# Experts stage of an audio tower: blocks of 500 tokens in four tiles instead of 374 in three, loops written out

### What is the reference?

```python
def _L0_ffn_ref(x, gate_w, gate_b, w1, b1, w2, b2, gamma, beta):
    gate_logits = x @ gate_w + gate_b                            # 64 -> 16
    topk_vals, topk_idx = jax.lax.top_k(gate_logits, 2)
    topk_w = jax.nn.softmax(topk_vals, axis=-1)
    h = relu(einsum('bsh,ehf->bsef', x, w1) + b1)                # 16 experts, 64 -> 128
    expert_out = einsum('bsef,efh->bseh', h, w2) + b2            # 128 -> 64
    sel = take_along_axis(expert_out, topk_idx[:, :, :, None], axis=2)
    moe = sum(topk_w[..., None] * sel, axis=2)
    y = x + moe
    return (y - mean(y)) / sqrt(var(y) + EPS) * gamma + beta
...
h = h + _L0_ffn_ref(_layernorm(h), ...)
```

### Which lines change?

- A block is 500 tokens in four full tiles of 125 (`TILES` = 4, `BLOCK` = 500). There are 24 blocks. The tokens are counted through, across the sequences, so `attended` and `out` are passed as rows. 24 x 500 is 32 more than 11968: the last block begins at row 11468 and computes the last 32 rows of the block before again.
- With full tiles a load is one DMA and a store is one DMA. The counts of `loaded` and `stored` go in steps of 16 per block instead of 32.
- The last store, whose first rows the store before it also writes, waits for that store.
- All products, copies and VectorE operations of a block grow by a third in columns (375 to 500) or in tiles (3 to 4). The steps, their order and the extents in `EXPERT` stay, but for the weights of load and store.
- `walk` is replaced in this stage by `walk_out`, which writes out all 29 iterations on every engine. The attention keeps `walk`.

```diff
-BLOCK = 2 * TOKENS
-TILES, TILE = 3, 125
-LAST_TILE = BLOCK - (TILES - 1) * TILE
+TILES, TILE = 4, 125
+BLOCK = TILES * TILE
+BLOCKS = -(-BATCH * TOKENS // BLOCK)
...
+def walk_out(chains, pieces, do):
+
+    order = chains_order(chains)
+    for i in range(pieces + len(chains) - 1):
+        for k, n in order:
+            if 0 <= i - k < pieces:
+                do(k, n, chains[k][n][0], i - k, (i - k) % RING, (i - k) // RING)
...
-    def parts(dram, blk):
-
-        full = (TILES - 1) * TILE
-        rows = dram[blk]
-        return rows[0:full, :].rearrange("(c p) e -> p c e", p=TILE), rows[full:BLOCK, :]
+    def rows_of(dram, blk):
+
+        first = min(blk * BLOCK, BATCH * TOKENS - BLOCK)
+        return dram[first:first + BLOCK, :].rearrange("(c p) e -> p c e", p=TILE)
...
-                first, last = parts(attended, blk)
-
                 if due(count := count_through(chains, 4, blk - RING)):
                     sp.wait_ge(finish_done, count)
-                sp.dma_start(hx[:, place, 0:TILES - 1, :], first).then_inc(loaded[place], 16)
-                sp.dma_start(hx[0:LAST_TILE, place, TILES - 1, :], last).then_inc(loaded[place], 16)
+                sp.dma_start(hx[:, place, :, :], rows_of(attended, blk)).then_inc(loaded[place], 16)
             elif name == "store":
-                first, last = parts(out, blk)
                 sp.wait_ge(finish_done, count_through(chains, 4, blk))
-                sp.dma_start(first, result[:, place, 0:TILES - 1, :]).then_inc(stored[place], 16)
-                sp.dma_start(last, result[0:LAST_TILE, place, TILES - 1, :]).then_inc(stored[place], 16)
-
-        walk(sp, chains, blocks, do)
+                if blk == blocks - 1:
+                    sp.wait_ge(stored[(blk - 1) % RING], 16 * ((blk - 1) // RING + 1))
+                sp.dma_start(rows_of(out, blk), result[:, place, :, :]).then_inc(stored[place], 16)
+
+        walk_out(chains, blocks, do)
...
-        walk(act, chains, blocks, do)
+        walk_out(chains, blocks, do)
...
-                    dve.wait_ge(loaded[place], 32 * turn + 32)
+                    dve.wait_ge(loaded[place], 16 * turn + 16)
...
-        experts(nc, ctx, ffn, attended.rearrange("(n b) l e -> n (b l) e", b=2),
-                out.rearrange("(n b) l e -> n (b l) e", b=2))
+        experts(nc, ctx, ffn, attended.rearrange("n l e -> (n l) e"),
+                out.rearrange("n l e -> (n l) e"))
```

More of the change, by code:

```diff
@@ L927 @@
 EXPERT = [in_turn(chain) for chain in [
-    [("load", 32, 2.3)],
+    [("load", 16, 2.3)],
     NORMALISE + [("turn", 1, 0.9), ("turned", 1, 0.7)],
@@ L937 @@
     + NORMALISE + [("gamma", 1, 0.4), ("beta", 1, 0.4), ("sum", 1, 0.4)],
-    [("store", 32, 2.3)]]]
+    [("store", 16, 2.3)]]]
 def chain_length(chain):
@@ L1472, in experts @@
     chains = EXPERT
-    blocks = BATCH * TOKENS // BLOCK
+    blocks = BLOCKS
     wide = [TILE, TILES, EXPERTS]
@@ L1500, in do @@
             if name == "load":
-                first, last = parts(attended, blk)
                 if due(count := count_through(chains, 4, blk - RING)):
                     sp.wait_ge(finish_done, count)
-                sp.dma_start(hx[:, place, 0:TILES - 1, :], first).then_inc(loaded[place], 16)
-                sp.dma_start(hx[0:LAST_TILE, place, TILES - 1, :], last).then_inc(loaded[place], 16)
+                sp.dma_start(hx[:, place, :, :], rows_of(attended, blk)).then_inc(loaded[place], 16)
             elif name == "store":
-                first, last = parts(out, blk)
                 sp.wait_ge(finish_done, count_through(chains, 4, blk))
-                sp.dma_start(first, result[:, place, 0:TILES - 1, :]).then_inc(stored[place], 16)
-                sp.dma_start(last, result[0:LAST_TILE, place, TILES - 1, :]).then_inc(stored[place], 16)
-        walk(sp, chains, blocks, do)
+                if blk == blocks - 1:
+                    sp.wait_ge(stored[(blk - 1) % RING], 16 * ((blk - 1) // RING + 1))
+                sp.dma_start(rows_of(out, blk), result[:, place, :, :]).then_inc(stored[place], 16)
+        walk_out(chains, blocks, do)
         for place in range(RING):
-            sp.wait_ge(stored[place], 32 * blocks // RING)
+            sp.wait_ge(stored[place], 16 * blocks // RING)
     @block.scalar
@@ L1659, in do @@
                 dve.wait_ge(finish_done, before)
-                if n == first_of_finish and due(32 * turn):
-                    dve.wait_ge(stored[place], 32 * turn)
+                if n == first_of_finish and due(16 * turn):
+                    dve.wait_ge(stored[place], 16 * turn)
                 normalise_step(dve, name, before, finish_done, total[:, place, :, :], result[:, place, :, :],
@@ L1675, in do @@
                    .then_inc(finish_done, 1)
-        walk(dve, chains, blocks, do)
+        walk_out(chains, blocks, do)
     @block.gpsimd
@@ L1691, in do @@
                 pool.tensor_tensor(root[:, 1, :], root[:, 1, :], power[:, :], ALU.pow).then_inc(finish_done, 1)
-        walk(pool, chains, blocks, do)
+        walk_out(chains, blocks, do)
     @block.tensor
@@ L1779, in do @@
                 last.then_inc(finish_done, 1)
-        walk(pe, chains, blocks, do)
+        walk_out(chains, blocks, do)
 def ssm_attention_experts_kernel(nc, x, ssm, att, ffn, out):
```

### Where does the old version spend its time?

How to read it: one execution, slowest core, us unless ns; L and a number is a source line. 1 busy time by engine, 2 the same in 40 slices (tenths; PEclk the granted TensorE clock), 3 DMA queues, 4 the chain that set the end, 5 groups by cost and what they waited for, 6 DMA issues and landing times. The chain is left out here.

```text
span 8685.3 us, 130398 instructions
## 1 busy us (share of the span) xinstructions
PE 6235.8 (72%) x43472; PEld 2525.8 (29%) x43472; DVE 7254.0 (84%) x7069; ACT 5481.4 (63%) x11398; POOL 6265.9 (72%) x4108
## 2 busy tenths in 40 slices
PE   5677667777777677777777676777777577768888
PEld 1222222222222222222222222222222245543333
DVE  6798888888888899988888898988888588865555
ACT  4576666666666677766666776766666455543333
POOL 4798888888888888888888888888888445530000
PEclk7788888788878888877888888888787699989999
DMA  4788888788888888888888888888887444430000
GB/s 159 244 277 270 269 267 268 265 274 271 273 268 268 267 286 279 279 268 264 269 267 267 274 279 270 278 271 269 267 271 271 152 122 127 131 98 7 7 7 7
DMA packets 979396, 1937.89 MB, mean 223 GB/s; under 512 B 583764, under 2 KB 666901, under 8 KB 978821
## 3 DMA queue, kind: packets, MB, share of 16 engines
q1 hardware_dynamic: 930500, 1918.43, 67.5%
q10 hardware_dynamic: 48320, 12.29, 0.9%
HBM read 1459.60 MB, written 438.45 MB: 219 GB/s over the span
## 5 line engine op out<-in xcount | busy, mean ns | idle before, releaser
L699 DVE TENSOR_TENSOR_SCAN h<-ps_d,b_x 128x750 f32<-128x750 f32 (+1 forms) x3584 | 5876.7, 1700 | 724.0 <-ACT ps_d L607 432.9
L607 ACT ACTIVATE ps_d<-ps_d,decay 128x750 f32<-128x750 f32 (+2 forms) x6144 | 3497.6, 630 | 1964.9 <-PE ps_d L824 1864.2
L736 POOL TENSOR_TENSOR b_x<-b_x,b_in 128x750 f32<-128x750 f32 x2048 | 3288.1, 1650 | 341.4 <-ACT c_out L593 189.1
L824 PE MATMUL ps_d<-stack,pick 128*128 128x238 bf16 (+6 forms) x9728 | 2109.6, 328 | 1304.2 <-DVE h L699 1230.5
L739 POOL TENSOR_TENSOR b_x<-b_x,b_in 128x750 f32<-128x750 f32 (+1 forms) x1536 | 2475.9, 1644 | 776.0 <-DMA b_x<-u_rows 766.7
L853 PE MATMUL ps_y<-h,c_out 128*32 128x256 f32 x21504 | 1899.9, 439 | 252.6 <-ACT y_sb L625 241.7
L824 PEld LDWEIGHTS ps_d<-stack,pick 128*128 128x128 bf16 x9728 | 751.7, 105 | 2963.1 <-DVE h L699 2313.3
L625 ACT ACTIVATE y_sb<-ps_y 128x512 f32<-128x512 f32 (+1 forms) x1408 | 838.3, 595 | 124.1 <-PE ps_y L853 117.3
L853 PEld LDWEIGHTS ps_y<-h,c_out 128*32 128x32 f32 x21504 | 485.9, 116 | 1046.5 <-ACT y_sb L625 510.2
L1688 POOL TENSOR_TENSOR root_ffn<-root_ffn,power_ffn 125x3 f32<-125x3 f32 x32 | 27.3, 852 | 706.5 <-DVE root_ffn L1001 706.5
L1651 DVE TENSOR_TENSOR weighted<-ps_m,active 128x375 f32<-128x375 f32 x512 | 257.6, 545 | 299.9 <-ACT active L1533 296.6
(11 more groups left out here) (168 smaller groups left out, 5526.9 us busy)
## 6 DMA issues: line engine op xcount, KB each, us to landing
b_x<-u_rows SPq DMA_DIRECT2D x1536, 750.0 KB, 5.4
y_scratch<-y_sb SPq DMA_DIRECT2D x384, 768.0 KB, 6.9
b_x<-u_rows SPq DMA_DIRECT2D x256, 748.0 KB, 5.2
spread<-rel_sc SPq DMA_DIRECT2D x128, 423.0 KB
y_scratch<-y_sb SPq DMA_DIRECT2D x128, 384.0 KB, 4.6
pos<-spread SPq DMA_DIRECT2D x128, 280.5 KB
stack<-part SPq DMA_DIRECT2D x96, 187.5 KB, 6.4
y_nat<-y_scratch SPq DMA_DIRECT2D x1024, 12.0 KB, 3.9
```

Source lines behind the costliest of these rows:

```text
L607: last = act.activation(d, d, ACT.Exp, scale=decay[:, stage, e:e + 1])
L699: dve.tensor_tensor_scan(h[:, g % 2, place * wide:(place + 1) * wide], ps_d[:, d_slot(stage, s), 0:wide], b_x[:, slot, half:half + wide], ...
L736: last = pool.tensor_tensor(b_u, b_u, b_in[0][:, 0:n], ALU.mult)
L824: last = pe.matmul(to[:, a:b], pick[:, r, :], stack[stage][:, q, a - j * n:b - j * n], start=True, stop=True)
```

### How fast was the old version?

| | |
|---|---|
| three runs | 8659.78, 8664.68, 8687.25 us (median 8664.68) |
| the profiled execution's own time | 8687.06 us |
| its span | 8685.3 us |
| mean granted TensorE clock | 0.832 of 2.4 GHz |
| busy over the span | PE 72%, DVE 84%, ACT 63%, POOL 72% |

### Did it help?

Run time went down by 0.97%.

| | before | after |
|---|---|---|
| runs, median (lowest to highest), us | 8671.04 (8659.78 to 8687.25), 4 runs | 8597.48 (8582.48 to 8606.53), 4 runs |
| profiled execution, its span | 8687.06, 8685.3 | 8582.48, 8580.7 |
| end of the attention, from the span's start | 7769.17 | 7749.37 |
| experts stage (from there to the span's end) | 916.1 | 831.3 |

The ratio on record is 0.9903, with a 95% interval from 0.9878 to 0.9929: 84 us less (62 to 106). The two medians of the table differ by 73.6 us, which lies in that interval too. The forecast was 85.5 us less and a time of 8579 us; the median is 18 us above that, inside the stated range. The profiled execution of the kernel before lies at the upper end of its runs and that of the change is the lowest of its four, so their spans differ by more, 104.6 us. The stage, of which the change consists, is 84.8 us shorter in the two profiles.

What follows compares the result with a forecast made beforehand. TensorE paces the experts stage, 85% busy, in a chain through three engines. 7769.2 + 64.1 + 20 x 33.4 + 88.6 + 9.9 = 8600 us against 8685.3; against the median, 8579 us, range 8545 to 8622.

Steps and rivals of the forecast that it cites:

- the chain through three engines: Experts stage: TensorE's mixing product waits for VectorE's `weighted`, which waits for ScalarE's `active`; TensorE 85% busy, full only in part.
- The sum of 6.15 us: One experts block, 375 to 500 columns: growth added stretch by stretch, from 25.92 us, where a third would be +8.64.
- TensorE's waits would stay: TensorE's idle places in a block stay about as they are; VectorE chain and TensorE work ahead each grow by 0.8.
- Prices of columns: Cost of 125 more columns: wide VectorE operation +0.13 us, ScalarE +0.10, TensorE column step +0.11, group of four matmuls +0.21.
- The clock term: 1.35 us per block lost with TensorE at 1.2 GHz, kept unchanged; could go to 0 or double.
- The jumps: Four jumps back in the experts loop, 3.6 us each; writing the loop out wins 14.5 us.
- The ends: Stage start to first `moeT` 55.6 to 64.1 us, last three intervals 73.1 to 88.6, tail 9.3 to 9.9.
- Loads, stores, the new wait: SP's single transfers save 0 us (between -0.4 and +1); waiting for the previous store costs 0, at most some 3.
- All columns: Rival: no part of a block's time is fixed; block 36.4 us, only 15 us less, 8650; chance 0.08.
- Late code: Rival: written-out code not delivered in time, 3.6 us in each of 23 later blocks, 8662, no change; chance 0.04.
- The clock as the way to a slower kernel: Rival: longer blocks spend much more time at 1.2 GHz; all eight pairs there give 8980 us; chance 0.05.
- The point that I gave: Clock rival's threshold: gain gone from 3.9 us per block above 33.4, roughly 13 to 15 us at 1.2 GHz.

Runs made afterwards that it cites:

- the run with two tiles: The changed kernel with two tiles, 48 blocks of 250 tokens, all else the same: stage 1143.4 us against 831.3.
- the change again: The changed kernel profiled once more, nothing altered: stage 830.2 us for 831.3, shortest interval 31.87 us.
- the fill: Extra unread matmuls in TensorE's two longest waits; added to the changed kernel with 250-token blocks: stage 1009.7 us for 1143.4.

### Why was the prediction right?

**What bounds the stage.** Right: the chain through three engines grew, piece by piece, by what was forecast for it (table above). The sum of 6.15 us came out as 5.96; no piece is off by more than 0.08. That TensorE's waits would stay was only nearly so: they grew by 0.09 and 0.26 us.

**Prices of columns.** VectorE's product at 500 columns takes 673 ns on the page (forecast 680), a full pair 2.55 (forecast 2.5 to 2.7).

**The clock term.** The loss of 1.35 us a block, kept unchanged for want of a row, measured 1.26. Its size was right and its reading incomplete: it looked like a constant of a block, and at 250 columns it is 3.4. Had the change been to narrower blocks, this term would have failed, as in the run with two tiles, by some 90 us. What the rows show is a clock of 0.95 with the waits and 1.00 with them filled. The Trainium skill, page "TensorE: Matmul & The Clock Gate", section "A second HAM failure mode: psum-queue depth-cycling", tells of a kernel in which TensorE idles briefly and often between groups of matmuls and its clock goes up and down; these runs agree: the waits are 1.38 and 1.47 us, and with them the granted clock is 0.95.

**The jumps.** 14.5 us forecast, 16.4 in the run with the loops out alone (repeats differ by 3). The price of one, 3.6 us, is a net one: against full-clock blocks an interval with a jump and the one behind it are 5.5 to 6.3 us longer at 375 columns, 2.3 of it time at 1.2 GHz, and 2.4 at 500. The forecast was good because the jumps' price was taken from the same kernel in which they went.

**The ends.** The terms were too small for this profile. From the attention's end to the first mark the stage takes 67.2 us, not 64.1. The first block runs with no cover and TensorE mostly at 1.2 GHz (clock 0.67 there, 0.69 before), which I had allowed for only in part; how much of the miss that makes was not taken apart. From the first `weighted` (7802.42 before, 7787.39 after) to the first mark it is 29.20 us for 22.38, 6.8 more where 5.3 stood. The last three intervals are 90.8, not 88.6: the last of them is 27.05 here and 23.85 to 24.49 in the other runs at this width with this order. In the change again the start is 68.8 and the last three 86.2, so the second miss belongs to this execution (granted clock 0.87 to 0.94 in its three intervals, 0.94 to 1.00 in those of the repeat). The tail is 10.6, not 9.9. Together that is 6.0 us too little; the 20 intervals, at 33.13 instead of 33.4, gave 5.3 back. So the stage sum of 830.6 us against 831.3 is closer than its terms are, and that much of it is luck.

**Loads, stores, the new wait.** Nothing, as forecast; one wait for a load, 9.3 us at the start, and no difference with two transfers. SP's wait for the store before was over at 8554.1 us, and the last store went out at 8577.60, just as VectorE's last step ended:

```profile
8577.15 0.43 DVE L1679 TENSOR_TENSOR result_ffn<-result_ffn,hx_ffn 125x256 f32<-125x256 f32 x1
8577.60 0.26 SPq L1516 DMA_DIRECT2D out_dram<-result_ffn  x1
```

**The rivals.** All columns: refuted, a block is 33.1 and not 36.4. Late code: refuted, between the marks VectorE's longest idle time without a releaser is 0.33 us in the change and 0.34 with the loops out alone. The clock as the way to a slower kernel: it did not happen here, but it is a real cost, as the run with two tiles shows, where it is 134 us of the stage. The rest of that run's surplus is the fixed part of twice as many blocks: with the fill it is still 178 us over the change. The point that I gave, 13 to 15 us of a block at 1.2 GHz and a clock under 0.8, doesn't follow from its own figures. At 1.35 us lost for 5.5 us at that level, the loss of 5.25 us in a block of 37.3 takes 21 us, a clock near 0.71.

**What I could not foresee** was the level of a single run: the stage starts anywhere within 69 us, which is nearly the whole effect. It is the reason to read such a change in its stage.

### What carries over to other kernels?

For a change of block size, split one block into its chain and price each piece at both sizes; the shortest interval between block marks tests that split, and the mean above it is another quantity, here the clock's. If TensorE paces a stage but waits in it, find out first what the waits do to its clock: filling them with nine unread matmuls a block brought 29 us of 831, and removing one by the order of the steps brought 57. The price of a loop's jump depends on what covers it and on what the standstill does to the clock, so it shouldn't be taken from one block size to another.

### What was unexpected about the hardware?

- TensorE fell to 1.2 GHz in most blocks, though its longest waits there are only 1.2 to 1.5 us, two in a block of 26 to 32 us, and the next longest 0.9 to 1.0: granted clock 0.90 to 0.95, and 1.00 with the two filled in the written-out wide kernel.
- The loss grows when a block gets shorter, though the waits get shorter too: 1.3 us a block at 500 columns, 1.4 at 375, and 3.4 at 250, where the two waits are 1.25 and 1.00 us.
- Behind a jump back VectorE stands still for 2.6 to 2.8 us and then for 0.8 to 1.2 at 375 columns, and for 2.5 to 2.7 and 0.7 to 0.9 at 500. With the waits filled the clock then fell at 375 columns, behind a TensorE wait of 2.8 us, and not at 500, behind waits of 1.7 and 1.9. No run took VectorE's code apart from the other engines'.
